# Moving the preparation of the next scan job, the token statistics and one output row to other units of a hand-written five-engine schedule

## The chip, the cores and the metric

The kernel runs on one core of one Trainium2 chip. The metric is the device time of one execution in microseconds (us), as the median of the runs. Five engines work side by side, each on its own list of instructions in order, and wait for one another on semaphores: TensorE (PE: matmuls, with its weight loads shown as PEld), VectorE (DVE), ScalarE (ACT), GpSimd (POOL) and SyncE (SP: it issues the DMAs).

## The reference

A small vision tower on 32 images. A linear tokenizer averages 4 features into 256 tokens of width 256, and a class token is put ahead (257 positions). Layer 0 is a Mamba mixer of four blocks: two in a row forwards, two in a row on the reversed sequence, joined by a merge product. Then come a mixture of experts, an attention layer and a routed feed-forward layer, each after a layer norm. The change is in the Mamba part alone, of which this is one block:

```python
xn = _layer_norm(x, g, b)
xz = xn @ in_w
xs, z = jnp.split(xz, 2, axis=-1)
xc = silu(causal_conv(xs, conv_w, 4 taps, per channel) + conv_b)
delta = jax.nn.softplus(xc @ xd_w @ dtp_w + dtp_b)
Bm = xc @ xB_w
Cm = xc @ xC_w
dA = jnp.exp(delta[..., None] * A)              # 512 channels x 16 states
dBx = (delta * xc)[..., None] * Bm[:, :, None, :]
# h_t = dA_t * h_{t-1} + dBx_t ;  y_t = sum over the 16 states of h_t * C_t
y = _ssm_scan(dA, dBx, Cm) + D * xc
return y * jax.nn.silu(z) @ out_w + res
```

## The kernel before

`mamba_phase` runs first, then `tail_phase` (the other layers). The mamba phase takes the images in 16 groups of 2. A group has four jobs, one for each Mamba block, written `jj` = 1 to 4 (job 0 is the first of all, the loop body over `g` runs jobs 1 to 4 fifteen times, and the last group ends with jobs 1 to 3). In a job the 512 channels are 4 rows of 128 partitions, and each row has 16 states, so a job has 64 states. It is written as 32 units `u` of two states, 8 units to a row.

What the engines do for each state:
- POOL forms `bu` (L488), four states ahead of the scan.
- ACT forms the decay factors (L713), about two states ahead, as the two PSUM slots of `decay` allow. Right after the two units in `silu_at` three states each have their decays made early, into `early_decay` in SBUF, so that ACT is free for a Silu: it must load another activation table, run one big Silu and load the table back.
- DVE scans the two images (L904, two instructions to a state). Three states of four are then multiplied by C on DVE (L920), the fourth on POOL (L497).
- PE adds the result into `y_ps` by a transposing matmul (L1151; `add_state`, four instructions to a state). PE's unit `u` adds states 2u-2 and 2u-1. A row begins with the skip products (L1144), which wait until ACT has copied the row before out of `y_ps` into `y_t` (L690, `token_rows`).
- PE then turns the row back (`channel_rows`, L1163: this is `y0` to `y3`), and DVE multiplies it by the gate (L940, `output`) at the end of the unit in `y_at`.

Between the states, the same lists hold the rest: the out projections `o0`, `o1` of the job before (copied out by ACT, `stream_out`, L701), the gates `z0` to `z3`, the centring, squares and variance of the next job's layer norm, its input products `xs0` to `xs3`, its convolution `cv0` to `cv3`, the Silu of the convolution (L637), the projection `xp` (ACT copies it to `dtbc`, L646; SP then stores it and broadcasts B and C), the step products `dt0` to `dt3` and the softplus. Job 3 holds besides, for the next group, the mean over the tokens (`tmean` on PE, then `centre` on DVE, L863), their squares (`square_tokens` on ACT, L575), the variance `tvar` and `normalize("tok")` on DVE (L874). `CONV_AT` is 15: the input products of the next job start in unit 15, the Silu is in unit 24, `xp` in PE's unit 25.

All work products share three PSUM banks in `w_ps`. The list of keys (`one_job`, `later_keys`) fixes their order, and must be the order in which PE issues them. A product at place i uses for image 0 the bank of place i-2, and for image 1 the bank in the middle, which the product at place i-1 has used too (where that was a two-image product). So image 1 waits until the product before it has been read:

```python
i = slot(name, g, jj)
last = i - 2
if b == 1 and i > 0 and bank_count((final_key_at if is_final(g) else key_at)[i - 1][0]) == NB:
    last = i - 1
```

DVE's `centre(g, 4)` stands at the end of unit 5 of job 3, because `cen` also holds the softplus of the job's last row until then (it waits for `delta_ready`).

## Time and profile before

| what | value |
|---|---|
| median of 3 runs | 10942.57 us (10940.63 to 10953.64) |
| the profiled execution's own time | 10940.63 us |
| its span | 10938.9 us |
| granted TensorE clock, mean | 0.858 |
| first and last scan start | 118.9 us, 9210.0 us |
| the 15 loops of jobs 1 to 4 | about 570 us each |
| a unit of DVE with nothing beside its two states | 3.18 us where a state's product by C is POOL's, 3.75 us otherwise |

A job is found in the trace by its place among the 8192 scans: each job has 128 of them. The rows that are quoted come from the jobs 1 to 3 of one group, between 4284 and 4669 us: job 2 starts its unit 24 at 4493.30 us, and job 3 its unit 5 at 4551.80 us.

### The profile page before, as it was taken

How to read it: one execution, taken by the hardware profiler on the slowest of the kernel's cores; microseconds unless marked ns; L12 is line 12 of the kernel's file. 1: busy time of each engine (PE TensorE's matmuls, PEld its weight loads, DVE VectorE, ACT ScalarE, POOL GpSimd, SP SyncE). 2: the span in 40 equal slices, each digit the busy share in tenths (PEclk: the TensorE clock that was granted, in tenths of full speed). 3: DMA queues.
4: the chain of work that ended last, by engine and by line, in shares of the span. 5: the costliest groups of instructions: out<-in, count | busy, mean ns of one | idle time of the engine just before them, and what ended most of it. 6: DMA issues, size and time to landing. Idle time of an engine off the chain costs nothing. (4 is left out here: it accounts for less than half of the span.)

```text
span 10938.9 us, 153072 instructions
## 1 busy us (share of the span) xinstructions
PE 8561.2 (78%) x42776; PEld 6924.1 (63%) x42776; DVE 8862.5 (81%) x13553; ACT 5867.7 (54%) x8819; POOL 7543.3 (69%) x7270
## 2 busy tenths in 40 slices
PE   6777777777777777777777777777777776899998
PEld 5666666666656566666566666566666665677776
DVE  5999989998999898989898999999999996233332
ACT  4555555555555555555555555555555553444443
POOL 5888888888888888888888888888888885000000
PEclk8888888888888888888888888888888887999999
DMA  2212222222222221222222222221222221000000
GB/s 84 84 65 70 74 84 78 84 78 78 79 76 82 78 79 58 77 78 84 78 84 78 84 74 83 77 76 59 79 78 84 78 76 53 8 12 12 10 10 10
DMA packets 366114, 730.20 MB, mean 67 GB/s; under 512 B 143670, under 2 KB 188890, under 8 KB 365274
## 3 DMA queue, kind: packets, MB, share of 16 engines
q1 hardware_dynamic: 361560, 717.54, 18.6%
q8 instruction: 352, 5.77, 0.2%
q14 instruction: 488, 4.00, 0.1%
q10 hardware_dynamic: 3714, 2.89, 0.1%
HBM read 699.27 MB, written 21.05 MB: 66 GB/s over the span
## 5 line engine op out<-in xcount | busy, mean ns | idle before, releaser
L488 POOL TENSOR_TENSOR bu<-b_all,u_buf 128x514 f32<-128x514 f32 x4096 | 4956.7, 1234 | 117.5 <-DVE h_ps L904 62.2
L713 ACT ACTIVATE decay<-delta,neg_a 128x512 f32<-128x512 f32 x3712 | 2546.0, 689 | 2976.1 <-DVE h_ps L904 2067.9
L904 DVE TENSOR_TENSOR_SCAN h_ps<-decay,bu 128x256 f32<-128x256 f32 x5534 | 3761.7, 737 | 410.3 <-ACT decay L713 243.3
L1151 PE MATMUL y_ps<-ident,ch 128*128 128x128 f32 x16384 | 2667.8, 311 | 907.9 <-DVE ch L920 440.5
L1151 PEld LDWEIGHTS y_ps<-ident,ch 128*128 128x128 f32 x16384 | 2202.8, 161 | 1405.9 <-DVE ch L920 651.0
L497 POOL TENSOR_TENSOR ch<-ch,c_all 128x512 f32<-128x512 f32 x1024 | 1429.5, 1396 | 1372.3 <-DVE ch L904 1372.2
L920 DVE TENSOR_TENSOR ch<-h_ps,c_all 128x512 f32<-128x512 f32 x3072 | 1977.3, 671 | 0.0
L904 DVE TENSOR_TENSOR_SCAN ch<-decay,bu 128x256 f32<-128x256 f32 x1890 | 1388.2, 735 | 1.0
L1036 PE MATMUL w_ps<-xn,in_w 128*128 128x257 f32 x4096 | 1087.8, 411 | 166.1 <-ACT xn L604 102.9
L1036 PEld LDWEIGHTS w_ps<-xn,in_w 128*128 128x128 f32 x4096 | 801.7, 208 | 328.3 <-issue 100.4
L1494 POOL TENSOR_TENSOR rstd_F<-h_F 128x514 f32<-128x514 f32 x16 | 17.5, 1095 | 1434.4 <-DMA h_F<-h_mid 1434.4
L1036 PE MATMUL w_ps<-xs_pad,diag_store 128*128 128x257 f32 x4096 | 962.2, 383 | 0.0
L1036 PEld LDWEIGHTS w_ps<-xs_pad,diag_store 128*128 128x128 f32 x4096 | 754.6, 192 | 94.7
L904 DVE TENSOR_TENSOR_SCAN h_ps<-early_decay,bu 128x256 f32<-128x256 f32 x610 | 700.1, 1199 | 42.5 <-POOL bu L488 27.6
L1036 PE MATMUL w_ps<-sz,out_w 128*128 128x257 f32 x2048 | 499.7, 386 | 120.5 <-ACT x_b L701 59.7
L1036 PEld LDWEIGHTS w_ps<-sz,out_w 128*128 128x128 f32 x2048 | 376.7, 191 | 183.5 <-ACT x_b L701 67.1
L1036 PE MATMUL w_ps<-dtbc,dt_w 32*128 32x257 f32 x1024 | 433.0, 545 | 64.4 <-ACT rstd L657 61.9
L1036 PE MATMUL w_ps<-xc,xp_w 128*64 128x257 f32 x1024 | 314.2, 475 | 166.5 <-ACT xc L637 166.5
L1144 PE MATMUL y_ps<-skip_diag,xc 128*128 128x128 f32 x2048 | 333.5, 316 | 112.2 <-ACT y_t L690 112.2
L1144 PEld LDWEIGHTS y_ps<-skip_diag,xc 128*128 128x128 f32 x2048 | 314.4, 228 | 136.4 <-ACT y_t L690 100.7
L940 DVE TENSOR_TENSOR sz<-w_ps,sz 128x512 f32<-128x512 f32 x256 | 176.1, 688 | 260.8 <-PE w_ps L1163 257.2
L1163 PE MATMUL w_ps<-ident,y_t 128*128 128x128 f32 x1024 | 187.4, 314 | 225.9 <-ACT y_t L690 225.9
(250 smaller groups left out, 11649.4 us busy)
## 6 DMA issues: line engine op xcount, KB each, us to landing
b_all<-bc_dram SPq DMA_DIRECT2D x512, 514.0 KB, 8.2
c_all<-bc_dram SPq DMA_DIRECT2D x512, 514.0 KB, 9.4
in_w<-in_L_attn_in_w SPq DMA_DIRECT2D x64, 1024.0 KB, 5.0
x_in<-in_x SPq DMA_DIRECT2D x128, 256.0 KB, 2.6
out_w<-in_L_attn_out_w SPq DMA_DIRECT2D x64, 512.0 KB, 3.9
h_mid<-h_cur SPq DMA_DIRECT2D x32, 257.0 KB, 2.1
h_F<-h_mid SPq DMA_DIRECT2D x16, 514.0 KB, 3.7
out<-o_sb SPq DMA_DIRECT2D x64, 86.0 KB
```

Source lines behind the costliest of these rows:

```text
L488: pool.tensor_tensor(bu[:, s % NBU, :, :].rearrange("p b s -> p (b s)"), b_all[:, n // NU, n % NU, :, :].rearrange("p b s -> p (b s)"), u_ ...
L497: pool.tensor_tensor(h, h, c_all[:, n // NU, n % NU, :, 1:], ALU.mult).then_inc(pool_c_done, 1)
L713: func(decay_slot(jj, s).rearrange("p (b t) -> p b t", b=NB), delta[:, c, :, 1:S], ACT.Exp, scale=neg_a[:, k, c, n:n + 1]).then_inc(decays ...
L904: last = dve.tensor_tensor_scan(h[:, cols], decay_slot(jj, s)[:, cols], bu[:, s % NBU, b, 1:], bu[:, s % NBU, b, 0:1], ALU.mult, ALU.add)
L920: dve.tensor_tensor(ch[:, s % NPR, :].rearrange("p (b t) -> p b t", b=NB), h_ps[:, s % NU, :].rearrange("p (b t) -> p b t", b=NB), c_all[: ...
L940: dve.tensor_tensor(sz[:, c, :, 1:], banks(f"y{c}", g, jj).rearrange("p (b t) -> p b t", b=NB), sz[:, c, :, 1:], ALU.mult).then_inc(read_o ...
L1036: last = pe.matmul(w[0:rows, b, 0:S], lhs, rhs, start=(i == 0), stop=(i == len(terms(b)) - 1))
L1144: pe.matmul(y_ps[:, k, :], xc[:, jj % 2, c, b, 1 + half * P:1 + (half + 1) * P], skip_diag[:, :], start=(k == 0), stop=False, skip_group_c ...
L1151: last = pe.matmul(y_ps[:, k, :], ch[:, s % NPR, k * P:(k + 1) * P], ident[:, :], is_transpose=True, start=False, stop=(n == NST - 1 and k ...
L1163: last = pe.matmul(w[:, k * P:(k + 1) * P], y_t[:, k, :], ident[:, :], is_transpose=True, start=True, stop=True, skip_group_check=True)
L1494: pool.tensor_tensor(rstd[s][:, :, :], h[s][:, 0, :, :], h[s][:, 1, :, :], ALU.add).then_inc(h_summed[s], 1)
```

## The change

`CONV_AT` becomes a function: 15 in jobs 2 and 4, 14 in jobs 0, 1 and 3. In these three the input products start in PE's unit 13, the convolution is spread one half product to a unit over units 14 to 17, the Silu is in unit 23, `xp` in unit 24, the step products, softplus and step sizes one unit sooner. `y1` goes behind `cv1` in them. `y2` goes from ahead of `xp` to behind it in every job, at unit 25, or 26 in jobs 2 and 4. In jobs 2 and 4, where the Silu stays in unit 24, the copy `token_rows` of unit 24 is no longer pulled ahead of the early decays and the Silu, but follows them. In job 3, `tmean` goes to PE's unit 1, ahead of `o0` and `o1`; `o1` and the two `stream_out` come one unit later; squares, `tvar`, its inverse deviation and `normalize("tok")` one unit earlier; the layer norm of the next job and `y0` one unit earlier. DVE's `centre(g, 4)` keeps its place. No instruction of arithmetic or DMA is added or taken away.

```diff
     def one_job(jj, more):
 
         keys = [("y3", jj - 1)]
+        keys += [("tmean", 4)] if jj == 3 and more else []
         keys += [("o0", jj - 1), ("o1", jj - 1)]
-        keys += [("tmean", 4)] if jj == 3 and more else []
+        keys += [("tvar", 4)] if jj == 3 and more else []
...
-        for name, before in [("y2", "xp"), ("y1", "cv1")] + [("y0", "t0"), ("y0", "xs0")]:
+        for name, before in [("y2", "dt0"), ("y1", "cv1" if jj in (2, 4) else "xs2")] + [("y0", "t0"), ("y0", "xs0")]:
...
     def y_at(jj):
-        return {3: 12, 4: 15}.get(jj, 11), CONV_AT + 3, CONV_AT + 10
+        return (15 if jj == 4 else 11), 18, (26 if jj in (2, 4) else 25)
 
     def silu_at(jj):
 
-        return gates_at(jj) + 4, CONV_AT + 9
+        return gates_at(jj) + 4, conv_at(jj) + 9
...
     def norm_at(jj):
-        return {3: 9, 4: 12}.get(jj, 8)
+        return 12 if jj == 4 else 8
+
+    def conv_at(jj):
+        return 15 if jj in (2, 4) else 14
...
# ScalarE
-                if u in (4, 5) and not first:
-                    stream_out(g, jj - 1, u - 4)
-                if jj == 3 and not last and u == 7:
+                if u in (4 + (jj == 3), 5 + (jj == 3)) and not first:
+                    stream_out(g, jj - 1, u - 4 - (jj == 3))
+                if jj == 3 and not last and u == 6:
                     inverse_deviation("tok", g, 4)
...
-                if jj == 3 and not last and u == 5:
+                if jj == 3 and not last and u == 4:
                     square_tokens(g, 4)
...
                     lead(g, jj, NU * u + NDP + 1, last)
-                    if u == silu_at(jj)[1]:
-                        token_rows(g, jj, u // PAIRS - 1)
                     if u in silu_at(jj):
                         for i in range(NDS):
                             decays(g, jj, NU * u + NDP + 2 + i)
                     after_odd(g, jj, u, first, last)
-                    if u % PAIRS == 0 and u != silu_at(jj)[1] and not (first and u == 0):
+                    if u % PAIRS == 0 and not (first and u == 0):
                         token_rows(g, jj - (u == 0), (u // PAIRS - 1) % CI)
...
# VectorE
-                    elif u in (30, 31) and not last:
-                        size = g, jj + 1, u - 30
+                    elif u - conv_at(jj) in (15, 16) and not last:
+                        size = g, jj + 1, u - conv_at(jj) - 15
...
-                    if jj == 3 and u == 8:
+                    if jj == 3 and u == 7:
                         normalize("tok", g, 4)
-                    if u == {3: 13, 4: 15}.get(jj, 12):
+                    if u == (15 if jj == 4 else 12):
                         normalize("job", g, jj + 1)
...
# TensorE
+                    if jj == 3 and not last and u == 1:
+                        token_mean(g, 4)
                     if not first:
                         if u == 2:
                             out_projection(g, jj - 1, 0)
-                        if u in (3, 4):
-                            out_projection(g, jj - 1, 1, part=[u - 3])
-                    if jj == 3 and not last and u == 4:
-                        token_mean(g, 4)
-                    if jj == 3 and not last and u == 6:
+                        if u in (3 + (jj == 3), 4 + (jj == 3)):
+                            out_projection(g, jj - 1, 1, part=[u - 3 - (jj == 3)])
+                    if jj == 3 and not last and u == 5:
                         variance("tok", g, 4)
...
-                    step = u - CONV_AT
-                    if step == 3:
+                    step = u - conv_at(jj)
+                    if conv_at(jj) == 14 and step < 4:
+
+                        step += 1
+                        if step in (3, 4):
+                            conv(g, jj + 1, 1, part=[step - 3])
+                    elif step == 3:
                         conv(g, jj + 1, 1)
```

ACT's copies of the input products and of the convolution, and POOL's convolution weights, follow the same shift.

## Rows read from the trace of the kernel before

**Rows 1.** Page of the profile, busy time of each engine over the whole span.
```profile
PE 8561.2 (78%) x42776; PEld 6924.1 (63%) x42776; DVE 8862.5 (81%) x13553; ACT 5867.7 (54%) x8819; POOL 7543.3 (69%) x7270
```

**Rows 2.** Waits, whole trace: us in total, times, longest.
```profile
DVE sz L940 <- PE w_ps L1163: 257.2, 131, 5.0
...
DVE h_ps L904 <- ACT decay L713: 243.3, 143, 5.2
```

**Rows 3.** Timeline, VectorE, job 2, units 25 to 28: start, length, line.
```profile
4500.36 0.69 DVE L940 TENSOR_TENSOR sz<-w_ps,sz 128x512 f32<-128x512 f32 x1
...
4501.44 1.40 DVE L904 TENSOR_TENSOR_SCAN h_ps<-early_decay,bu 128x256 f32<-128x256 f32 x2 [0.39 <-POOL bu L488]
...
4505.18 2.34 DVE L904 TENSOR_TENSOR_SCAN h_ps<-early_decay,bu 128x256 f32<-128x256 f32 x2
...
4509.60 1.40 DVE L904 TENSOR_TENSOR_SCAN h_ps<-decay,bu 128x256 f32<-128x256 f32 x2 [2.09 <-ACT decay L713]
...
4512.10 1.39 DVE L904 TENSOR_TENSOR_SCAN h_ps<-decay,bu 128x256 f32<-128x256 f32 x2
```

**Rows 4.** Timeline, ScalarE, the same stretch.
```profile
4497.22 0.58 ACT L690 ACTIVATE y_t<-y_ps 128x512 f32<-128x512 f32 x1
...
4500.95 1.92 ACT L637 ACTIVATE xc<-xc 128x2056 f32<-128x2056 f32 x1
...
4502.88 1.28 ACT L638 ACT_TABLE_LOAD   x1
...
4508.40 0.59 ACT L646 ACTIVATE dtbc<-w_ps 64x514 f32<-64x514 f32 x1 [4.24 <-PE w_ps L1036]
```

**Rows 5.** Timeline, TensorE, the same stretch.
```profile
4498.85 1.04 PE L1151 MATMUL y_ps<-ident,ch 128*128 128x128 f32 x8
...
4499.72 0.60 PE L1163 MATMUL w_ps<-ident,y_t 128*128 128x128 f32 x4
...
4502.92 5.37 PE L1036 MATMUL w_ps<-xc,xp_w 128*64 128x257 f32 x16 [2.60 <-ACT xc L637]
```

**Rows 6.** Windows, TensorE: stretch, length, busy (instructions), granted clock, DMA, GB/s.
```profile
4362.30:4366.00 3.70, 3.70 (x17) 1.00 0.02 4
...
4502.90:4508.20 5.30, 5.28 (x16) 0.68 0.00 0
...
4529.10:4531.00 1.90, 1.90 (x8) 0.50 1.00 407
```

**Rows 7.** Timeline, VectorE, job 3, units 5 to 9.
```profile
4555.64 1.29 DVE L863 TENSOR_TENSOR cen<-h_next,w_ps 128x514 f32<-128x514 f32 x2
...
4556.85 1.39 DVE L904 TENSOR_TENSOR_SCAN h_ps<-decay,bu 128x256 f32<-128x256 f32 x2
...
4567.09 2.35 DVE L874 TENSOR_TENSOR x_f<-cen,rstd 128x514 f32<-128x514 f32 x2
...
4569.36 2.67 DVE L904 TENSOR_TENSOR_SCAN h_ps<-decay,bu 128x256 f32<-128x256 f32 x4
```

**Rows 8.** Timeline, ScalarE, job 3, the squares of unit 5.
```profile
4556.97 1.16 ACT L575 ACTIVATE sq<-cen 128x514 f32<-128x514 f32 x2 [1.78 <-DVE cen L863]
```

**Rows 9.** Timeline, TensorE, job 3: half of o1, the mean, the variance.
```profile
4546.61 1.90 PE L1036 MATMUL w_ps<-sz,out_w 128*128 128x257 f32 x8
...
4553.57 2.03 PE L1036 MATMUL w_ps<-h_next,mean_w 128*128 128x257 f32 x8
...
4558.93 1.90 PE L1036 MATMUL w_ps<-sq,mean_w 128*128 128x257 f32 x8
```

**Rows 10.** Windows, VectorE, units 9 to 13: job 1, then job 3.
```profile
4288.33:4315.24 26.91, 22.98 (x35) 0.83 0.17 46
...
4569.36:4595.44 26.08, 25.59 (x35) 0.81 0.16 48
```

**Rows 11.** Timeline, VectorE, job 1: early states of unit 11, y1 at unit 18.
```profile
4295.96 5.42 DVE L904 TENSOR_TENSOR_SCAN h_ps<-early_decay,bu 128x256 f32<-128x256 f32 x4
...
4333.58 0.69 DVE L940 TENSOR_TENSOR sz<-w_ps,sz 128x512 f32<-128x512 f32 x1 [1.08 <-PE w_ps L1163]
```

More of the change, by code:

```diff
@@ L55, in one_job @@
         keys = [("y3", jj - 1)]
+        keys += [("tmean", 4)] if jj == 3 and more else []
         keys += [("o0", jj - 1), ("o1", jj - 1)]
-        keys += [("tmean", 4)] if jj == 3 and more else []
+        keys += [("tvar", 4)] if jj == 3 and more else []
         keys += [("m0", 3), ("m1", 3)] if jj == 4 else []
         gates = [(name, jj) for name in gates_of_job]
-        if jj == 3 and more:
-            gates = gates[:1] + [("tvar", 4)] + gates[1:]
         return keys + gates + later_keys(jj, preparation(jj + 1, jj == 2 and more) if more or jj < 3 else [])
     def later_keys(jj, keys):
-        for name, before in [("y2", "xp"), ("y1", "cv1")] + [("y0", "t0"), ("y0", "xs0")]:
+        for name, before in [("y2", "dt0"), ("y1", "cv1" if jj in (2, 4) else "xs2")] + [("y0", "t0"), ("y0", "xs0")]:
             at = [i for i, key in enumerate(keys) if key[0] == before]
@@ L777, in after_even @@
                     inverse_deviation("job", g, jj + 1)
[L778 removed]
+                if u == (16 if jj == 4 else 13):
                     gain_and_bias(g, jj + 1)
[L780 removed]
+                if u == inputs_at(jj) // 2 and inputs_at(jj) % 2 == 0:
                     conv_input(g, jj + 1, 0)
[L782 removed]
+                if u == (inputs_at(jj) + 1) // 2 and inputs_at(jj) % 2:
                     conv_input(g, jj + 1, 1)
[L784 to L790 removed]
+                if u == 16 + 2 * later:
+                    conv_output(g, jj + 1, 0)
+                if u == 18 + later:
+                    conv_output(g, jj + 1, 1)
+                if u in (19 + later, 20 + later):
+                    conv_input(g, jj + 1, u - 17 - later)
+                if u in (22 + later, 23 + later):
+                    conv_output(g, jj + 1, u - 20 - later)
+                if u == 25 + later:
                     projections(g, jj + 1)
[L792 to L794 removed]
+                if u in (26 + later, 27 + later):
+                    softplus_start(g, jj + 1, u - 26 - later)
+                if u == 28 + later:
                     softplus_log(g, jj + 1, 0)
@@ L818, in after_odd @@
                     tokens(g, 4, (u - 13) // 2)
-                if u == CONV_AT + 1:
-                    conv_input(g, jj + 1, 0 if jj == 4 else 1)
+                if u == inputs_at(jj) // 2 and inputs_at(jj) % 2 == 0:
+                    conv_input(g, jj + 1, 1)
+                if u == inputs_at(jj) // 2 and inputs_at(jj) % 2:
+                    conv_input(g, jj + 1, 0)
                 if u == silu_at(jj)[1]:
                     conv_silu(g, jj + 1)
-                if u in (CONV_AT + 12, CONV_AT + 13):
-                    softplus_powers(g, jj + 1, u - CONV_AT - 12)
-                if u == CONV_AT + 14:
+                if u in (26 + later, 27 + later):
+                    softplus_powers(g, jj + 1, u - 26 - later)
+                if u == 28 + later:
                     softplus_log(g, jj + 1, 1)
@@ L828, in after_odd, with inputs_at @@
                     softplus_powers(g, jj + 1, 2)
+            def inputs_at(jj):
+                return {2: 32, 4: 33}.get(jj, 28)
             def lead(g, jj, s, last):
```

22 lines of the change are left out of this document (5 added, 17 removed).

## The prediction

> **What bounds the kernel now.** I read the page first. Over the span no engine is full, and the two highest are VectorE (DVE, 81%) and TensorE (PE, 78%) [rows 1]; but DVE's work is the scans and their products, and these end at about 9210 us: its share is much higher there and low behind. The change is in the scans' part alone, so I take DVE's list there as the path: whatever idle time a move adds to it or takes from it is paid or won in full, fifteen times over. Then I read the waits. What DVE waits for in this part is mainly two things: 257.2 us for turned-back rows (`y0` to `y3` from PE) and 243.3 us for decays from ACT [rows 2]. Last I read the timelines of DVE, ACT and PE over the places that the diff touches, for one group of images. The groups repeat each other closely.
>
> **Part 1: `y2` behind `xp`, the copy behind the Silu (jobs 2 and 4).** Before, ACT copies row 2 out at 4497.22, ahead of the early decays, the table load and the Silu [rows 4]. PE can therefore add states 48 and 49 and turn `y2` back at 4499.72, and DVE multiplies it at 4500.36 without a wait [rows 3, 5]. Only then PE sits 2.60 us until the Silu is done, and runs `xp` for 5.37 us [rows 5].
>
> After, this turns round. Without the copy the Silu's chain starts 0.5 us earlier, so the load behind it ends at 4502.88 + 1.28 - 0.5 = 4503.7, and the copy (0.58) at 4504.2 [rows 4]. PE's list has the skip products and the states 48 and 49 ahead of `xp`, and they wait for that copy. Their cost is 1.05 us (from the copy's end at 4497.80 to 4498.85) and 0.87 (4498.85 to 4499.72) [rows 4, 5], so `xp` starts at 4506.2, not at 4502.92. With 5.3 us for it, 1.0 for the states 50 and 51 and 0.6 for `y2`, the row is there at 4513.1. DVE has finished unit 26 at 4500.36 + 3.74 = 4504.1 (3.74 is unit 26's own length, 4501.44 to 4505.18) [rows 3]. It waits 9.0 us where it waited for nothing. The product and the gap behind it (0.69 + 0.39) bring it to 4514.2. The old wait of 2.09 us for a decay in unit 27 is swallowed; unit 27 took 6.92 us, is 4.83 without that wait, and 3.8 if the early scan runs at its short length (1.3, not 2.34), since POOL has then formed its four states ahead and stands still. So unit 28 starts at 4518.0, against 4512.10 [rows 3]: **+5.9 us**, +6.9 if the scan stays long.
>
> PE's clock is the open part. After 2.60 us of rest `xp` ran at a granted 0.68 in this job and 1.00 in job 1, and a piece at 0.50 (1.2 GHz, against 2.4 at 1.00) needs 1.90 us for eight adds, where it is 1.04 otherwise [rows 5, 6]. After, PE rests some 8 us. The burst from the skip products to `y2` is 7.0 us at full clock, 8.8 as costed, and at most 14 at half throughout: the upper end is +11.2. The lower end is +5.9. A loss below that would need `y2` sooner than the Silu, which PE's order excludes. I take **+7** for each, nearer the rows of this job than to half throughout.
>
> The Trainium skill, "TensorE: Matmul & The Clock Gate", Part 1, says that the throttled clock is the default and that activity releases it. This trace agrees as far as a burst behind a rest shows it (0.68). By that rule alone the whole burst would come nearer to the +11.2.
>
> **Part 2: the preparation one unit earlier (jobs 1, 3 and 0).** Two effects.
>
> The convolution's products are spread so that PE is not late with `y1`: now DVE waits 1.08 us at it in job 1 [rows 11], and ACT's copy of row 1 stands behind one evacuation, as before. I take **-1.1** in each of these jobs (0 if the wait stays, -1.8 if job 3's is larger, which 257.2 us over 131 waits, 2.0 each, allow [rows 2]).
>
> At the end, `y2` is again behind `xp`. With job 2's rows as pattern the Silu (over at 4502.87) is over one unit of 3.75 and the copy's 0.5 sooner, at 4498.6. Then `xp` takes 3.7 to 5.3, the skip products and the states 48 and 49 1.9, `y2` 0.6: ready at 4504.8 to 4506.5. DVE's unit 25 now holds two early states in a unit, whose four scans took 5.42 us in job 1 where four plain ones take 2.67 [rows 11, 7], so it is done at 4500.36 + 2.75 = 4503.1 and waits 1.7 to 3.4 us. Product and gap, unit 26 (3.2) and unit 27 (3.75, the 2.09 of ACT is gone) give 4512.8 to 4514.5, against 4510.4 (at full clock, `xp` 1.7 shorter) to 4512.1: **+2.4**, ends +1.5 and +4.5. The step sizes, one unit sooner, are the same work of DVE: nothing, and there is nothing to win at the next job's start, where DVE has no wait in jobs 2 to 4.
>
> The Trainium skill, "SBUF — State Buffer", section "SBUF: two separate sides", has VectorE with two SBUF inputs and GpSimd exclude each other for a whole instruction. That fits the long early scans; by it the 2.75 us are paid wherever two early states share a unit, as I have done from the row.
>
> **Part 3: the token statistics (job 3).** `tmean` moves from PE's unit 4 to unit 1, but its reader, DVE's `centre`, stays at the end of unit 5 (4555.64 to 4556.93 [rows 7]). Three things follow.
>
> (a) ACT's squares now stand at the end of its unit 4, so ACT waits there for `centre`, and the decay of state 12 comes behind the squares (4556.97 + 1.16) with 0.7 of its own: DVE's unit 6 starts at 4558.85, not at 4556.85 [rows 7, 8]: 2.0 us.
>
> (b) `o0` is now the key behind `tmean`, and its image 1 uses the middle bank that `tmean` holds until `centre` has read it. PE stops in unit 2 for some 14 us, and nothing that is queued behind is done: the adds of units 3 to 5, `o1`, `tvar`, `z0`. From 4556.9 it must do, at full clock, half of `o0` (1.74 for the eight instructions plus 0.43, 2.17), adds of units 3 and 4 (0.87 each), half of `o1` (2.17), adds of unit 5 (0.87), the other half (2.17), `tvar` (1.74) and `z0` (1.74) [rows 5, 9]: 12.6 us, `z0` is there at 4569.6.
>
> (c) ACT's list in unit 6 is: decay of state 14, `stream_out` of `o1`, `Ln` and `Exp` of `tvar`, copy of `z0`, decay of state 15. So that decay comes at 4569.6 + 0.6 + 0.7 = 4570.9. DVE's unit 7 (start 4562.3) has state 14 at once and state 15 only then: it waits 7 us. Two scans, two products and `normalize("tok")` (1.3 to 2.35) lead to 4574.9 or 4575.9, and unit 8 (3.2) to 4578.1 or 4579.1, against 4569.36 [rows 7]: **+9.2** between +8.7 and +9.7, and with PE at a lower clock after its long rest +2 (up to +6). I take **+11.2**.
>
> From unit 9 to 13 job 3 becomes like job 1, where these five units take 26.91 us against 26.08 [rows 10]: **+0.8**.
>
> **The sum.** Jobs 1 to 4 of a group: -1.1 + 2.4 = 1.3; 7; 11.2 + 0.8 - 1.1 + 2.4 = 13.3; 7. That is 28.6 us. Fifteen loops give 429, job 0 1.3 and the last group's jobs 1 and 2 8.3 (its job 3 prepares nothing and has no tokens): +439. On the profiled execution's 10940.6 that is 11380; the median of the runs lies 2 us above it, which I leave out. With all lower ends a group gives 21.4 (5.9 twice; job 3 8.7 + 0.8 - 1.8 + 1.5 = 9.2; job 1 0.4) and the time is about 11270. With all upper ends it gives 46 and about 11640.
>
> **Rivals.**
> - *A smaller loss.* PE isn't held in unit 2 of job 3 for the bank, or what it holds doesn't reach ACT's unit 6; then part 3 is 2.0 + 0.8. A group gives 20.2, the time is 11250. For it: DVE has no wait at `y_added` that far ahead. Against it: the bank rule quoted from the code. 17%.
> - *PE's clock.* Every burst behind a longer rest runs at half. For it: 0.68 and 0.50 in the rows 6; against: those pieces lie in stretches of a few us. Groups of 36 to 46, time 11500 to 11640. It is also what the clock page of the Trainium skill would make of the bursts. 15%.
> - *Faster.* `y2` isn't the last to come in units 25 and 26, since PE finds `xp` done in time. It decides if PE has `xp` behind it before DVE ends its unit, that is if Silu and `xp` together took under 2.6 us after the copy, not 8. Then only the gains are left: 1.1 twice, and about 1.9 of the decay waits of unit 27 in each of three jobs, perhaps 5 a group, time 10860. For it: DVE's two large waits are of just the kinds that the change touches. 4%.
> - *No change.* The added waits take the place of equal ones. 2%.
> - My forecast, within 11300 to 11460: 62%.
>
> The range is 11200 to 11530: it holds the forecast, the smaller loss and half of the clock's case. A measurement tells some 0.2% (22 us) from no change. Faster by more 4%, within 2%, slower 94%.
>
> **What would show it.** In the trace after: DVE's wait for PE at L940 should grow from 257.2 us by about (9 x 31 + 2.5 x 31), to over 550. PE's skip products of row 3 in jobs 2 and 4 should wait for `y_t` behind the second table load. In job 3, `out_w` products should wait 12 us or more for DVE's `cen`, then DVE's second scan of unit 7 for ACT's decay. The wait at `y1` should go in jobs 1 and 3. I am wrong if `y2` is turned back before `xp`, if PE goes past `o0` before DVE's `centre`, or if waits of that size lie on DVE already and only change their name.

## The result: 11426.99 us, 4.45% slower

The changed kernel takes 11426.99 us (median of 4 runs, 11422.36 to 11435.52). The kernel before, on the same chip, takes 10941.6 us. The ratio is 1.0445 with an interval of 1.0432 to 1.0458. That is 485 us more; the forecast had 439 more. The profiled execution took 11426.99 us, with a mean granted clock of 0.84 (0.858 before).

Both kernels were compared by the scans: a job's length is the time from its first scan to the first of the next, taken as the mean over the 15 loops.

| length, us | job 1 | job 2 | job 3 | job 4 | a group |
|---|---|---|---|---|---|
| before | 136.5 | 142.6 | 140.1 | 151.0 | 570.3 |
| after | 141.1 | 148.1 | 155.6 | 157.2 | 602.0 |
| difference | +4.5 | +5.5 | +15.5 | +6.1 | +31.7 |
| forecast | +1.3 | +7 | +13.3 | +7 | +28.6 |

Fifteen loops make 475 us; job 0 adds 2.6 and the last group's three jobs 11.9. So all of the loss lies in the scans' part, and no part of it behind the last scan.

The page after, busy time of each engine:

```profile
PE 8675.4 (76%) x42776; PEld 6977.0 (61%) x42776; DVE 8852.6 (77%) x13553; ACT 5872.3 (51%) x8819; POOL 7499.2 (66%) x7270
```

This answers to [rows 1]. The counts are the same. DVE is busy for 10 us less than before in a span that is 486 us longer, so the loss is idle time of DVE and not work. PE is busy for 114 us more with the same instructions: it ran more of them at the lower clock.

The waits after, whole trace (us in total, times, longest):

```profile
DVE sz L948 <- PE w_ps L1171: 618.0, 177, 10.0
...
POOL bu L489 <- DVE h_ps L912: 362.3, 138, 8.0
...
DVE h_ps L912 <- ACT decay L714: 298.4, 175, 7.7
...
PE y_ps L1152 <- ACT y_t L691: 251.2, 34, 8.2
...
PE w_ps L1044 <- DVE cen L871: 180.8, 15, 12.5
```

The first answers to the first of [rows 2] (lines have moved by 8): DVE's wait for turned-back rows went from 257.2 to 618.0 us, by 361. The third answers to the second of [rows 2]: the wait for decays went from 243.3 to 298.4, by 55. The last two are the causes that the forecast named: 34 waits of up to 8.2 us of PE's skip products for ACT's copy (before: 66 of up to 3.0, 112.2 us in all), and 15 waits of some 12 us each of an `out_w` product for DVE's `centre`, one in each loop (before: none). The line of POOL, which had 62.2 us before, comes up again at the end.

**Jobs 2 and 4, units 25 to 28.** VectorE, ScalarE and TensorE in job 2 (start, length, line, and in brackets the idle time before it and who ended it):

```profile
4727.60 2.22 DVE L912 TENSOR_TENSOR_SCAN h_ps<-early_decay,bu 128x256 f32<-128x256 f32 x2
...
4740.28 0.69 DVE L948 TENSOR_TENSOR sz<-w_ps,sz 128x512 f32<-128x512 f32 x1 [7.50 <-PE w_ps L1171]
4741.36 1.40 DVE L912 TENSOR_TENSOR_SCAN h_ps<-early_decay,bu 128x256 f32<-128x256 f32 x2 [0.39 <-DVE sz L948]
```

```profile
4727.85 1.92 ACT L638 ACTIVATE xc<-xc 128x2056 f32<-128x2056 f32 x1
4729.78 1.28 ACT L639 ACT_TABLE_LOAD   x1
4731.07 0.60 ACT L691 ACTIVATE y_t<-y_ps 128x512 f32<-128x512 f32 x1
4738.90 0.59 ACT L647 ACTIVATE dtbc<-w_ps 64x514 f32<-64x514 f32 x1 [7.23 <-PE w_ps L1044]
```

```profile
4731.72 2.08 PE L1152 MATMUL y_ps<-skip_diag,xc 128*128 128x128 f32 x8 [8.23 <-ACT y_t L691]
4733.59 1.58 PE L1159 MATMUL y_ps<-ident,ch 128*128 128x128 f32 x8
4735.10 3.68 PE L1044 MATMUL w_ps<-xc,xp_w 128*64 128x257 f32 x16
...
4739.65 0.60 PE L1171 MATMUL w_ps<-ident,y_t 128*128 128x128 f32 x4
```

The reader is to see one chain. ACT's copy of row 2 now follows the second table load, where in [rows 4] it led. PE's skip products wait 8.23 us for it. Then the skip products, four states, `xp` and `y2` run in one burst of 8.5 us, and DVE, which had done its unit, waits 7.50 us. In [rows 3] it had no wait for `y2`, and one of 2.09 us in unit 27, which is gone here. The loop shown has the shortest of these waits: over the loops they are 8.8 us on the mean in job 2 and 9.1 in job 4. Over the 15 loops unit 26 grew by 10.8 us, and units 25 and 27 shrank by 1.2 and 3.2: 6.5 us net in job 2, and 7.0 in job 4.

**Job 3, units 4 to 8.** VectorE, ScalarE and TensorE:

```profile
4788.57 1.28 DVE L871 TENSOR_TENSOR cen<-h_next,w_ps 128x514 f32<-128x514 f32 x2
...
4791.73 1.40 DVE L912 TENSOR_TENSOR_SCAN h_ps<-decay,bu 128x256 f32<-128x256 f32 x2 [1.89 <-ACT decay L714]
...
4796.39 0.75 DVE L912 TENSOR_TENSOR_SCAN ch<-decay,bu 128x256 f32<-128x256 f32 x1 [3.26 <-ACT decay L714]
...
4807.33 1.40 DVE L912 TENSOR_TENSOR_SCAN h_ps<-decay,bu 128x256 f32<-128x256 f32 x2 [7.66 <-ACT decay L714]
```

```profile
4789.88 1.16 ACT L576 ACTIVATE sq<-cen 128x514 f32<-128x514 f32 x2 [4.26 <-DVE cen L871]
...
4802.38 0.60 ACT L702 ACTIVATE o_f<-w_ps 128x514 f32<-128x514 f32 x1 [6.00 <-PE w_ps L1044]
...
4806.12 0.60 ACT L675 ACTIVATE sz<-w_ps 128x514 f32<-128x514 f32 x1 [0.56 <-PE w_ps L1044]
```

```profile
4789.90 3.80 PE L1044 MATMUL w_ps<-sz,out_w 128*128 128x257 f32 x8 [12.47 <-DVE cen L871]
...
4796.97 1.90 PE L1044 MATMUL w_ps<-sz,out_w 128*128 128x257 f32 x8
```

PE stood 12.47 us in front of image 1 of `o0`, until DVE's `centre` had read the bank. When it went on, the half of `o0` took 3.80 us; the same eight instructions of `o1` took 1.90 seven microseconds later. ACT's copy of `o1` therefore waited 6.00 us, then came the copy of `z0`, and only behind it the decay that DVE's unit 7 waits 7.66 us for. In [rows 7] none of these scans waits. Units 5 to 9 grew by 10.4 us together (+1.8, +2.8, +9.0, -2.4, -0.7).

**TensorE's clock** in both places (stretch, length, busy, granted clock, DMA, GB/s):

```profile
4731.70:4735.10 3.40, 3.38 (x16) 0.56 0.02 5
4735.10:4738.80 3.70, 3.70 (x18) 1.00 0.00 0
4789.80:4794.40 4.60, 4.50 (x11) 0.50 0.00 0
```

Behind 8.2 us of rest PE begins with a stretch at 0.56 on the mean, and behind 12.5 us at 0.50, which is the level of 1.2 GHz. `xp`, the next piece of the first burst, has 1.00, 2.4 GHz. So it ran at full clock in 3.68 us, where [rows 5] has 5.37: the skip products ahead of it have paid for the slow piece.

**Job 1.** VectorE from two scans ahead of `y1` to the product of `y1`, and then its first scans of job 2; and ScalarE ahead of the first of these waits:

```profile
4544.13 1.40 DVE L912 TENSOR_TENSOR_SCAN h_ps<-decay,bu 128x256 f32<-128x256 f32 x2 [0.40 <-ACT decay L714]
...
4551.65 1.40 DVE L912 TENSOR_TENSOR_SCAN h_ps<-decay,bu 128x256 f32<-128x256 f32 x2 [0.47 <-ACT decay L714]
...
4557.69 0.69 DVE L948 TENSOR_TENSOR sz<-w_ps,sz 128x512 f32<-128x512 f32 x1 [0.28 <-PE w_ps L1171]
...
4616.09 1.40 DVE L912 TENSOR_TENSOR_SCAN h_ps<-decay,bu 128x256 f32<-128x256 f32 x2 [1.70 <-POOL bu L489]
```

```profile
4542.92 0.60 ACT L622 ACTIVATE xs_pad<-w_ps 128x514 f32<-128x514 f32 x1 [1.75 <-PE w_ps L1044]
```

The wait at `y1` is 0.28 us, where [rows 11] has 1.08: the spread convolution does what it was expected to do. But two scans ahead of it now wait 0.40 and 0.47 for decays. The first of these stands on ACT's list behind an evacuation of the input products, which itself waited 1.75 us for PE (the last line), and the second behind one of the convolution. Nothing is left of the gain. At the end of the job DVE waits 1.70 us for POOL's first `bu` of the next job, a wait that the forecast didn't have.

### The profile page after: what moved, and what is told of

It reads as the page before. It is cut to its first block and busy times, and to the rows that moved or that the text cites. A ratio compares the mean times of both kernels' runs of the same rounds, so it can differ in the third digit from the quotient of the medians.

```text
span 11425.2 us, 153089 instructions
## 1 busy us (share of the span) xinstructions
PE 8675.4 (76%) x42776; PEld 6977.0 (61%) x42776; DVE 8852.6 (77%) x13553; ACT 5872.3 (51%) x8819; POOL 7499.2 (66%) x7270
## 5 line engine op out<-in xcount | busy, mean ns | idle before, releaser
L489 POOL TENSOR_TENSOR bu<-b_all,u_buf 128x514 f32<-128x514 f32 x4096 | 4943.6, 1231 | 427.0 <-DVE h_ps L912 362.3
L912 DVE TENSOR_TENSOR_SCAN h_ps<-decay,bu 128x256 f32<-128x256 f32 x5468 | 3727.1, 738 | 498.9 <-ACT decay L714 298.4
L912 DVE TENSOR_TENSOR_SCAN ch<-decay,bu 128x256 f32<-128x256 f32 x1956 | 1439.4, 736 | 40.7 <-ACT decay L714 36.4
L1044 PE MATMUL w_ps<-xn,in_w 128*128 128x257 f32 x4096 | 1111.8, 417 | 221.1 <-ACT xn L605 160.1
L912 DVE TENSOR_TENSOR_SCAN h_ps<-early_decay,bu 128x256 f32<-128x256 f32 x676 | 774.3, 1201 | 48.6 <-DVE sz L948 42.6
L1044 PE MATMUL w_ps<-sz,out_w 128*128 128x257 f32 x2048 | 527.9, 403 | 292.2 <-DVE cen L871 180.8
L948 DVE TENSOR_TENSOR sz<-w_ps,sz 128x512 f32<-128x512 f32 x256 | 176.5, 689 | 618.0 <-PE w_ps L1171 618.0
L1152 PE MATMUL y_ps<-skip_diag,xc 128*128 128x128 f32 x2048 | 362.1, 334 | 251.2 <-ACT y_t L691 251.2
L1152 PEld LDWEIGHTS y_ps<-skip_diag,xc 128*128 128x128 f32 x2048 | 339.7, 244 | 280.1 <-ACT y_t L691 259.7
```

The lines of the kernel that those rows point to most:

```text
L489: pool.tensor_tensor(bu[:, s % NBU, :, :].rearrange("p b s -> p (b s)"), b_all[:, n // NU, n % NU, :, :].rearrange("p b s -> p (b s)"), u_ ...
L912: last = dve.tensor_tensor_scan(h[:, cols], decay_slot(jj, s)[:, cols], bu[:, s % NBU, b, 1:], bu[:, s % NBU, b, 0:1], ALU.mult, ALU.add)
L948: dve.tensor_tensor(sz[:, c, :, 1:], banks(f"y{c}", g, jj).rearrange("p (b t) -> p b t", b=NB), sz[:, c, :, 1:], ALU.mult).then_inc(read_o ...
L1044: last = pe.matmul(w[0:rows, b, 0:S], lhs, rhs, start=(i == 0), stop=(i == len(terms(b)) - 1))
L1152: pe.matmul(y_ps[:, k, :], xc[:, jj % 2, c, b, 1 + half * P:1 + (half + 1) * P], skip_diag[:, :], start=(k == 0), stop=False, skip_group_c ...
```

## The experiments

Ratios are against the kernel before with a 95% interval. "A job's mean" is as in the table above. All kernels start from the one before, unless said otherwise.

### One part each: y2 behind xp in jobs 2 and 4

```diff
-        for name, before in [("y2", "xp"),
+        for name, before in [("y2", "dt0" if jj in (2, 4) else "xp"),
...
-        return {3: 12, 4: 15}.get(jj, 11), CONV_AT + 3, CONV_AT + 10
+        return {3: 12, 4: 15}.get(jj, 11), CONV_AT + 3, CONV_AT + (11 if jj in (2, 4) else 10)
...
-                    if u == silu_at(jj)[1]:
+                    if u == silu_at(jj)[1] and jj not in (2, 4):
                         token_rows(g, jj, u // PAIRS - 1)
```

> The kernel before with part 1 alone: in jobs 2 and 4 the copy of row 2 behind the Silu, y2 behind xp at unit 26. Theory (each part has its own place and the costs add): about +6.2 us in each of 31 jobs, +190 us, near 11130, with a wait of 8 to 9 us for PE at the end of unit 26. Rival (one slack shared by all parts, the waits swallow each other): alone it would cost more, +250 or over, since no other part has eaten the slack. Rival (PE's clock is the cause): about +90, and the wait at unit 26 half as long.

Measured: 11145.9 us, ratio 1.0185 (1.0168 to 1.0202), 202 us more. Jobs 2 and 4 grew by 6.9 and 6.1 us and job 1 by 1.0; job 3 shrank by 0.6. The wait for turned-back rows rose to twice its size and the one for decays fell:

```profile
DVE sz L940 <- PE w_ps L1163: 525.7, 168, 10.1
...
DVE h_ps L904 <- ACT decay L713: 179.3, 118, 5.0
```

So part 1 alone costs 42% of the whole loss, near what was costed (7 us in each of 31 jobs, 217 us); the decay waits of unit 27 were swallowed, as the forecast said (243.3 to 179.3).

### The preparation one unit earlier, in jobs 0 and 1

Part 2 alone, and in jobs 0 and 1 alone: the changed kernel with everything of jobs 2 to 4 put back.

```diff
+    def conv_at(jj):
+        return 15 if jj > 1 else 14
...
+        for name, before in [("y2", "dt0" if jj < 2 else "xp"), ("y1", "cv1" if jj > 1 else "xs2")] + ...
```

> The kernel before with part 2 alone, and in jobs 0 and 1 alone (17 jobs). Theory: each job gains 0.9 us at y1, loses 1.2 us to decays that now stand behind the earlier copies of the input products in units 15 and 17, loses 2.8 us at y2 (units 25 to 27) and 1.6 us at the end of the job (units 29 to 31): +4.5 a job, +77 us, near 11018. Rival (only y2 costs): +2.4 less 1.1, +22 us. Rival (what follows in job 2 makes it good): no change.

Measured: 10997.62 us, ratio 1.0051 (1.0034 to 1.0067), 53 us more. Job 1 grew by 4.1 us and job 2 fell by 1.1. The waits for turned-back rows hardly move:

```profile
DVE sz L951 <- PE w_ps L1174: 266.2, 131, 4.1
```

The job itself costs three times what the forecast gave for one of this kind (1.3), and with what job 2 gives back some 3 us, which is 53 us over 17 jobs. It isn't the wait at `y2` that is larger: it is 2.8 us on the mean, where 1.7 to 3.4 were forecast. Units 15 to 18 take 0.3 us more, where 1.1 less were forecast, and units 29 to 31 take 1.6 more, where nothing was.

### The same, with the step sizes left in units 30 and 31

```diff
-                    elif u - conv_at(jj) in (15, 16) and not last:
-                        size = g, jj + 1, u - conv_at(jj) - 15
+                    elif u in (30, 31) and not last:
+                        size = g, jj + 1, u - 30
```

> As the run before it, but DVE's two step sizes of the next job stay in units 30 and 31. Theory (the 1.7 us wait for bu at the next job's first unit comes from DVE being done with the step sizes before POOL has formed delta, u and bu): that wait goes, and 17 times 1.6 us come back, about 27 us less than the run before it, near 10991. Rival (POOL is late for another reason, as its own start after the last state): the wait stays or grows and the time doesn't change.

Measured: 10991.04 us, ratio 1.0047 (1.0028 to 1.0065). Job 1 takes 1.4 us less than in the run before this one, and DVE's wait for `bu` at the start of job 2 is gone (all its waits for `bu`: 170.2 us in the run before this one, 142.8 here). But job 2 itself takes 1.1 us more, and the whole time differs by 7 us, which a measurement doesn't tell from nothing (the intervals overlap). So the place of the wait is shown, and that it costs the kernel something is not: most of it comes back in the next job.

### Part 3 alone: the token statistics in job 3

```diff
+        keys += [("tmean", 4)] if jj == 3 and more else []
         keys += [("o0", jj - 1), ("o1", jj - 1)]
-        keys += [("tmean", 4)] if jj == 3 and more else []
...
+                    if jj == 3 and not last and u == 1:
+                        token_mean(g, 4)
...
-                if jj == 3 and not last and u == 5:
+                if jj == 3 and not last and u == 4:
                     square_tokens(g, 4)
```

(with `o1`, both `stream_out`, `tvar`, the inverse deviation and `normalize("tok")` as in the change; `norm_at` and `y0` as before)

> The kernel before with part 3 alone: tmean in unit 1 ahead of o0, o1 and the copies one unit later, squares, variance and normalise of the tokens one unit earlier; the next job's layer norm and y0 stay at units 9 and 12. Theory: +10.4 us in each of 15 jobs, +156 us, near 11098, with PE waiting 12 us for DVE's centre ahead of o0's second half. Rival (job 3's loss is mostly that it lost its later y0): under +80 us.

Measured: 11102.88 us, ratio 1.0143 (1.0126 to 1.016), 159 us more. Job 3 grew by 10.8 us. Its waits, as above:

```profile
DVE h_ps L904 <- ACT decay L713: 398.9, 178, 7.7
...
PE w_ps L1036 <- DVE cen L863: 175.6, 15, 13.0
```

PE is held once a loop, and DVE pays at the decays, 156 us more than in [rows 2]. This is a third of the whole loss, within 3 us of what was expected.

### The bank alone, and the squares late

The forecast gave 2.0 us of part 3 to the squares that were pulled ahead, and the rest to the bank. Here only `tmean` and `o1` move; the squares, `tvar` and what follows stay in their units.

```diff
-                if jj == 3 and not last and u == 4:
+                if jj == 3 and not last and u == 5:
                     square_tokens(g, 4)
```

(against the kernel of the run above; `tvar`, inverse deviation and `normalize("tok")` go back as well)

> Part 3 without its earlier squares, variance and normalise: tmean in unit 1 ahead of o0, o1 and the copies one unit later, the rest of the token statistics as before. Theory (PE held at o0's second half by the bank that tmean keeps until centre is the main cost; the squares ahead of decay 12 are hidden by the later wait for decay 13): nearly all of the loss stays, +8 to +10 us in each of 15 jobs, near 11075, and no wait at unit 6's first state. Rival (the squares ahead of decay 12 and the earlier variance in ACT's unit 6 are the main cost): under +4 a job, below 11005.

Measured: 11107.2 us, ratio 1.0149 (1.0132 to 1.0166), 162 us more: as much as the whole of part 3. Job 3 grew by 10.8 us again, only elsewhere (unit 6 by 4.8, unit 7 by 5.7, unit 8 by 0.6). PE is held for 174.7 us in 15 waits, as in the run above. The timeline of VectorE in job 3:

```profile
4631.65 1.27 DVE L863 TENSOR_TENSOR cen<-h_next,w_ps 128x514 f32<-128x514 f32 x2
...
4638.88 0.75 DVE L904 TENSOR_TENSOR_SCAN ch<-decay,bu 128x256 f32<-128x256 f32 x1 [4.65 <-ACT decay L713]
...
4647.81 1.40 DVE L904 TENSOR_TENSOR_SCAN h_ps<-decay,bu 128x256 f32<-128x256 f32 x2 [5.64 <-ACT decay L713]
```

So the 2.0 us of step (a) are not a term of their own. Without the early squares the wait of 1.89 us doesn't occur, and 4.65 + 5.64 stand where 3.26 + 7.66 stood: what sets the end is when PE has worked off what was behind the bank. So the cost lies in the move of `tmean` (`o1` and its copies, a unit later in both kernels, move with it, and weren't tried by themselves). The opposite, the squares moved without `tmean`, wasn't tried and can't be as the code stands: each would wait for the next in a circle, ACT's squares for `centre`, `centre` for `tmean`, `tmean` for the bank that `o1` holds, and `o1` for ACT's copy, which stands behind the squares.

### The reader moved along with its product

Part 3 alone, with `centre` one unit sooner on DVE (it can't go further ahead, since `cen` holds the softplus of the job's last row until POOL has read it):

```diff
-                    if jj == 3 and u == 5:
+                    if jj == 3 and u == 4:

                         dve.wait_ge...
```

> Part 3 as in the token run, with DVE's centre at the end of unit 4 instead of 5. Theory (PE's hold ends with the read of tmean): the burst on PE and all behind it come about 3.7 us sooner and the wait for decay 12 goes, so +6.5 us a job instead of +10.8, near 11045. Rival (the loss is set by the length of PE's burst, not by when it starts): unchanged at about 11100. Rival (tmean and its reader matched, nothing is left to lose): back at 10945.

Measured: 11058.12 us, ratio 1.0102 (1.0086 to 1.0119), 113 us more, and job 3 by 7.2 instead of 10.8. PE's hold, in the waits:

```profile
PE w_ps L1036 <- DVE cen L863: 117.9, 15, 9.2
```

PE's hold fell from 11.7 us a loop to 7.9, by one unit of DVE, and 3.6 us of it came back as time. So how long `tmean`'s bank stays unread is what part 3 costs, nearly one to one; the 7.9 us that are left stand against 7.2 us of loss.

### PE kept busy through its rests

From the changed kernel, with products of the identity with itself into a free bank, whose output nothing reads (each is two instructions in the trace), put ahead of the place where PE rests: 30 ahead of the skip products of unit 25 in jobs 2 and 4, and 45 ahead of `o0` in job 3.

```diff
+            def keep_busy(name, g, jj, n):
+                bank_free(name, g, jj, 0)
+                w = banks(name, g, jj)
+                for _ in range(n):
+                    pe.matmul(w[:, 0, 0:P], ident[:, :], ident[:, :], start=True, stop=True)
...
+                    if jj in (2, 4) and u == 25 and not last:
+                        keep_busy("xp", g, jj + 1, 30)
...
+                            if jj == 3 and not last:
+                                keep_busy("o0", g, jj - 1, 45)
```

> The changed kernel with idle products added on PE, of the identity with itself into a bank that is free and overwritten next: 30 ahead of the skip products of unit 25 in jobs 2 and 4, 45 ahead of o0 in job 3, about as long as PE's rests there. They compute nothing that is used. Theory (the bursts behind the rests start at half clock): with PE busy they run at 1.00, the half of o0 and the adds of job 3 take 3.9 us instead of 7, skip products and adds of jobs 2 and 4 1.9 instead of 3.4, about 6 us a group, -95 us against the changed kernel, near 11335. Rival (the granted clock has another cause): no gain, or a loss by the products' own time.

Measured: 11356.56 us, ratio 1.0378 (1.0361 to 1.0396), 70 us less than the changed kernel. Jobs 2 and 4 shrank by 2.3 and 2.1 us, job 3 by 0.8. TensorE in job 2, timeline and window, and then a window in job 3:

```profile
4692.43 6.86 PE L1168 MATMUL w_ps<-ident 128*128 128x128 f32 x60
...
4700.82 1.16 PE L1152 MATMUL y_ps<-skip_diag,xc 128*128 128x128 f32 x8 [1.53 <-ACT y_t L691]
4701.81 1.04 PE L1159 MATMUL y_ps<-ident,ch 128*128 128x128 f32 x8
```

```profile
4700.80:4702.85 2.05, 2.03 (x17) 1.00 0.00 0
4757.60:4761.10 3.50, 3.49 (x9) 0.55 0.00 0
```

In job 2 the fillers (the 60 instructions of the first line) kept the clock at 1.00 through 1.53 us of rest: the skip products took 1.16 us instead of 2.08, and the adds 1.04 instead of 1.58. In job 3 a rest of 1.98 us remained behind the fillers and half of `o0` still ran at 0.55; only the adds behind it were fast, so little came back. The fillers won back 2.2 us in jobs 2 and 4, about a third of their loss, and 0.8 in job 3, where half of `o0` stayed slow.

### Back to the kernel before: its own wait in unit 27

The change swallowed the wait of 2.09 us for a decay in unit 27 [rows 3], so I tried what that wait is worth in the kernel before. In it ACT waits 4.24 us for `xp` with its copy `dtbc` [rows 4], with the decays behind it. First, the copy goes behind the decay of state 55:

```diff
-                if u == CONV_AT + 11:
-                    projections(g, jj + 1)
                 if u in (CONV_AT + 12, CONV_AT + 13):
                     softplus_start(g, jj + 1, u - CONV_AT - 12)
...
                 if u == silu_at(jj)[1]:
                     conv_silu(g, jj + 1)
+                if u == CONV_AT + 11:
+                    projections(g, jj + 1)
```

> The kernel before with one move on ACT: the copy of xp (dtbc) stands behind the decay of state 55 instead of ahead of it in unit 26. Theory (DVE's wait of unit 27, 2.1, 1.9, 2.1 and 0.5 us in jobs 2, 3, 4 and 1, is only that decay's place in ACT's list; its PSUM slot is free long before): these waits go, -6.6 us a group, near 10845. Rival (what hangs on dtbc, the step products, gets late next): the wait moves to unit 28 or the next job, no change.

Measured: 10962.48 us (10 runs, 10952.2 to 10977.52), ratio 1.0016 (1.0006 to 1.0025). The expected gain of 96 us didn't come. Unit 27 is 2.2 us shorter in jobs 2 to 4, and units 28 to 30 are 1.2, 0.4 and 0.7 longer. VectorE there:

```profile
4529.36 0.75 DVE L904 TENSOR_TENSOR_SCAN ch<-decay,bu 128x256 f32<-128x256 f32 x1 [1.02 <-ACT decay L713]
...
4533.02 1.40 DVE L904 TENSOR_TENSOR_SCAN h_ps<-decay,bu 128x256 f32<-128x256 f32 x2 [0.28 <-ACT decay L713]
```

My theory that the place of the copy alone was the cause fell. What is taken from one unit is paid in the next three; my reading is that ACT's list behind `dtbc` is full through the softplus.

### The fillers in the kernel before, with and without the late copy

The rest ahead of `xp` is 2.60 us, and `xp` took 5.37 us at a clock of 0.68 [rows 5, 6]. 11 filler products go there, so that PE meets the Silu warm. In one kernel that is all; in the other the copy `dtbc` moves as well, behind the decays of states 55 and 56.

```diff
                     if step == 10:
+                        keep_busy("xp", g, jj + 1, 11)
                         projections(g, jj + 1)
...
-                if u == CONV_AT + 11:
+                if u == CONV_AT + 12:
                     projections(g, jj + 1)
```

(the second hunk in the second kernel only)

> The kernel before with the 11 idle products between y2 and xp alone; ACT's list as before. Theory (the decay of state 55 stands behind dtbc and this behind xp, so DVE's wait of unit 27 has the length of xp in it): the wait shrinks by the 1.7 us that xp gets shorter at full clock, in jobs 2, 3 and 4 nearly always, and job 1, whose xp has the full clock already, gains nothing: about -65 us, near 10880. Rival (the gain of the kernel with both moves came from the reordering on ACT): under 20 us.

> The kernel before with 11 idle products on PE between y2 and xp (they fill its 2.6 us of rest) and ACT's copy of xp behind the decays of states 55 and 56. Theory (ACT's list from dtbc on is the bound of units 27 to 30, so only an earlier xp or less in the list helps): xp runs at full clock, 1.7 us shorter, and ACT has 0.7 less behind it: about 2 us in each of the jobs 2, 3, 4 and less in 1, -90 us, near 10855. Rival (as in the run with dtbc behind one decay, the wait moves on to later units whatever is done): within 20 us of before.

Measured: the fillers alone 10883.27 us, ratio 0.9947 (0.9934 to 0.9961), 59 us less. With the late copy 10835.58 us, ratio 0.9902 (0.9887 to 0.9917), 111 us less. TensorE, its window over `xp`, and VectorE in unit 27, fillers alone:

```profile
4474.68 3.68 PE L1036 MATMUL w_ps<-xc,xp_w 128*64 128x257 f32 x16
```

```profile
4474.67:4478.36 3.69, 3.68 (x17) 1.00 0.00 0
```

```profile
4479.68 1.40 DVE L904 TENSOR_TENSOR_SCAN h_ps<-decay,bu 128x256 f32<-128x256 f32 x2 [0.40 <-ACT decay L713]
```

`xp` takes 3.68 us, not 5.37, at a granted clock of 1.00, and DVE's wait of 2.09 is 0.40. With the late copy as well, the waits for decays fall from 243.3 us [rows 2] to

```profile
DVE h_ps L904 <- ACT decay L713: 138.0, 101, 5.7
```

The late copy, which brought nothing with a slow `xp` (there it was put behind one decay, not two), goes with a further 52 us here (the difference of the two ratios, 0.45%, is outside both intervals).

### y0 one or two units later, and the two together

`y0` of jobs 0 and 1 is turned back one unit later and that of job 2 two units later, behind the next product, and the inverse deviation of the job's layer norm goes behind a decay.

```diff
-        return {3: 12, 4: 15}.get(jj, 11), CONV_AT + 3, ...
+        return {2: 13, 4: 15}.get(jj, 12), CONV_AT + 3, ...
...
-        ... [("y0", "t0"), ("y0", "xs0")]:
+        ... [("y0", "t1"), ("y0", "xs0")]:
```

> The kernel before with the opposite of what the change did to y0: y0 in unit 12 (jobs 0, 1, as in job 3) and 13 (job 2, between the two token products), and on ACT the Ln and Exp of the layer norm behind the second decay of their unit. Theory (DVE's wait of 3.5 us at y0 is only that PE's list has the variance ahead of it): the wait goes, 2.4 us in each of 33 jobs 0, 1 and 2, -75 us, near 10870. Rival (ACT's list then holds DVE up in the next units by as much): within 10 us of before.

> The two runs before it in one kernel. Theory: they touch different units and add, -165 us, near 10780. Rival (the time won at y0 is given back at units 27 to 30, since ACT is the bound there): no better than the better of the two.

Measured: `y0` later, 10917.41 us (11 runs), ratio 0.9977 (0.9968 to 0.9986), 29 us less where 75 were expected. VectorE in units 11 and 12 of job 1, before, and then in unit 12 with the later `y0`:

```profile
4306.01 0.69 DVE L940 TENSOR_TENSOR sz<-w_ps,sz 128x512 f32<-128x512 f32 x1 [3.45 <-PE w_ps L1163]
4307.09 1.40 DVE L904 TENSOR_TENSOR_SCAN h_ps<-early_decay,bu 128x256 f32<-128x256 f32 x2 [0.39 <-DVE sz L940]
...
4310.28 1.27 DVE L874 TENSOR_TENSOR cen<-cen,rstd 128x514 f32<-128x514 f32 x2
```

```profile
4284.90 2.18 DVE L904 TENSOR_TENSOR_SCAN h_ps<-early_decay,bu 128x256 f32<-128x256 f32 x2
...
4289.32 0.69 DVE L940 TENSOR_TENSOR sz<-w_ps,sz 128x512 f32<-128x512 f32 x1 [0.36 <-PE w_ps L1163]
4290.25 2.37 DVE L874 TENSOR_TENSOR cen<-cen,rstd 128x514 f32<-128x514 f32 x2 [0.24 <-DVE sz L940]
```

In job 1 unit 11 is 4.9 us shorter and unit 12 is 3.4 longer: the early scans and the normalisation, which took 1.40 and 1.27 us behind the wait, take 2.18 and 2.37 without it. That is 1.9 of the 3.4 us; the rest is the product of `y0` itself and its short wait, which have come over from unit 11. In job 2 the wait wasn't removed but moved: unit 11 is 4.9 us shorter there too, but `y0` in unit 13 again waits 3.56 us on the mean, where it waited 3.75 in unit 11. So two causes stand behind the missing 46 us.

Together with the fillers and the late copy it takes 10824.5 us (10817.91 to 10835.6), ratio 0.9889 (0.9874 to 0.9904), 122 us less. This is the best version: 1.1% faster than the kernel before, and by the medians 5.3% faster than the changed one. Its waits for turned-back rows are 196.9 us (257.2 before), and those for decays 110.0 (243.3 before).

## Why the prediction held, and where it missed

**What bounds it.** DVE's list in the scans' part was taken as the path, and idle time added to it as time in full. The two waits of [rows 2] grew by 416 us, DVE's own work stayed the same, and the time grew by 485; the rest is other idle time of DVE, which isn't taken apart here. The wait at L940, now L948, was to pass 550 us and is 618.0.

**The sum of the parts.** Part 1 alone is 202 us and part 3 alone 159. Part 2 is 53 in the 17 jobs 0 and 1 of the experiment; for the 32 jobs of the change I estimate 100 from it. `y0` and the norm of job 3 went from the places of their own to those of job 1, and units 10 to 13 of job 3 take 1.8 us more for it, 27 us in all (unit 9, 0.7 us shorter, is in part 3's 159 already). That is 488 against 485 us: within the noise and that estimate the parts add, and no fourth is seen.

**Part 1** (forecast +7 twice; measured 6.5 and 7.0 in units 25 to 27, and 6.9 and 6.1 for the whole jobs in the run of part 1 alone). The chain ran through the links that the forecast named. The wait was costed at 9.0 us and is 8.8 and 9.1 on the mean. In the loop shown it is 7.50, because DVE comes to it later: its unit 26 took 5.2 us without the wait and not the 3.74 that were put in, as its early scans ran long. The costs inside the burst were swapped: the skip products and states took 3.4 us instead of 1.9, and `xp` 3.7 instead of 5.3, since the clock rises with the burst and not with the product. That these two errors cancelled, 1.5 us too little and 1.6 too much, was in part luck: one slow piece had been counted, but in the wrong place. The clock rival with the whole burst at half (+11.2) is excluded in this loop: 0.56 for the first 3.4 us, 1.00 afterwards.

The Trainium skill, "TensorE: Matmul & The Clock Gate", Part 1, says that the throttled clock is the default and activity releases it. The windows agree (0.56, then 1.00), and the fillers show the other half: activity that is of no use holds it as well.

**Part 2** (forecast +1.3 a job; measured 4.5 in job 1): three steps of it.
- The gain of 1.1 at `y1` was mis-sized. The wait did shrink (job 1 from 1.2 to 0.3 us on the mean, job 3 from 1.8 to 0.4), but in job 1 units 15 to 18 take 0.3 us more than before, since two decays came late behind evacuations on ACT's list (0.40 and 0.47). I had followed ACT's list for the copy of row 1 and not for the decays beside it.
- The term for `y2`, +2.4, was right in size: units 25 to 27 took 2.8 more in job 1 and 1.9 in job 3, and the wait is 2.7 us in both, where 1.7 to 3.4 were forecast. (The ends put beside it, +1.5 and +4.5, don't follow from its figures, which give +0.7 and +4.1.)
- "The step sizes, one unit sooner: nothing" failed. The last units of a job grew by 1.6 us, with a wait of 1.70 for `bu` at the start of the next. My reading, from the place alone: before, POOL's chain of `delta`, `u` and `bu` for the next job ran beside DVE's step sizes in unit 31; they have gone from there and the chain has not moved. Putting them back removed the wait, but the whole time only by 7 us, so how much this costs stays open. Of the 4.1 us in job 1 of the second experiment, 1.1 came back in job 2.

**Part 3** (forecast 11.2 for units 5 to 8 and 0.8 for units 9 to 13; measured 11.1 and 1.1, and 10.8 for the whole job in the run of part 3 alone). PE was held for 12.47 us at the place named, `o0`'s second half, and DVE waited 7.66 us in unit 7 for the decay behind `z0`'s copy, where about 7 was forecast. Moving `centre` closer gave the time back in proportion. Step (a) predicted its 2.0 us wait well (1.89), but it isn't a separate cost. The clock's share of +2 was too small in the loop shown. PE's burst from the half of `o0` to `z0` took 16.2 us where 12.6 were costed at full clock, and 3.3 of the difference are the slow pieces: half of `o0` 3.80 instead of 1.90, a small product behind it 1.06 instead of 0.59, the adds 2.79 instead of 1.91. Units 5 to 8 grew by 12.0 us there. The forecast also had no wait in unit 6, where DVE waits 3.26 us for a decay behind ACT's copy of `o0`; like step (a) it is no cost of its own, since DVE then waits the less in unit 7. So the chain was right, and that the mean of 11.1 met 11.2 so closely is in part luck.

**The total.** The forecast was 47 us too low (439 for 486 on the profiled executions), and this is less than its errors. Part 2 in job 1 alone is 48 us over (3.2 us a job, fifteen times), and job 3 is 33 (2.2 us longer than forecast, with the same 1.6 us in its last units). Against that, jobs 2 and 4 cost 1.5 and 0.9 less than forecast, 36 us in all; job 2 was 1.1 shorter in the experiment on jobs 0 and 1 too, where nothing in it was changed. So the closeness of the sum owes something to errors of opposite sign. Two side sums of the forecast are off as well, without moving its range: the terms given for the smaller loss make 19.4 us a group and not 20.2, and those for all upper ends 47.9 with no gain at `y1`, and not 46.

## What to carry to other kernels

When a product is moved ahead, look at who holds its output buffer and move the reader too: in a list that is in order, an unread bank is a stop for everything behind it, here 12.5 us of PE for a product of 2. Follow each moved instruction on the list of the engine that evacuates it, to the last small operation beside it (here decays), since the gain of one wait is easily given to the next on the same list. When only the place of an instruction is changed to remove a wait, look for where the wait goes: here 29 of an expected 75 us came, and a loss of 17 in place of a gain of 96. Where the work that the wait was for became shorter, `xp` at full clock, nearly all came: 59 of 65 us.

## What the runs showed of the hardware

- **Useless products pay.** 11 filler products ahead of `xp` raise its granted clock from 0.68 to 1.00 and shorten it from 5.37 to 3.68 us; the whole kernel gains 0.53%. Behind the larger fillers a piece after 1.53 us of rest ran at 1.00 in job 2, and one after 1.98 us at 0.55 in job 3.
- **A busy GpSimd lengthens some of VectorE's work.** In the kernel before, all 128 single scans of early states during which POOL did nothing took 0.72 to 0.76 us, and the 264 during which POOL was busy for nine tenths or more took 1.58 us on the mean. The plain scans, whose decays lie in PSUM and not in SBUF, took 0.72 to 0.76 us either way, 5638 of them beside a busy POOL. So two early scans take 1.40 us behind a long wait of DVE and 2.18 to 2.34 without one; a normalisation 1.27 or 2.37. The Trainium skill, "SBUF — State Buffer", section "SBUF: two separate sides", says that a VectorE instruction with two SBUF inputs and a GpSimd one hold the port pair against each other for a whole instruction. The trace agrees: of the scans only those with both inputs in SBUF grow (0.74 to 1.58 us). While DVE waits, POOL gets its states ahead and then stands still (6.40 us in job 2 after, unit 26; all its waits of this kind rose from 62.2 to 362.3 us). DVE's next such work is then shorter, so a wait can cost less than its length.
- **Table loads.** Each of the 442 takes 1.28 us here, and 440 of them start 0.02 us behind the operation ahead. The Trainium skill, "ScalarE: Activation LUTs", "What ACT_TABLE_LOAD costs", gives about 1283 ns for the load, as measured here, and about 1380 ns of drain beside it for each switch; no gap of that length stands ahead of the loads here, and in 301 of 442 cases the next operation follows within 0.02 us.
